# Second layer of a fused kernel: the last two pairs of rows get node buffers of their own, and the last pieces of all four engines stand in written-out orders

**Trace summary.** How to read it: one execution, slowest core, us unless ns; L and a number is a source line. 1 busy time by engine, 2 the same in 40 slices (tenths; PEclk the granted TensorE clock), 3 DMA queues, 4 the chain that set the end, 5 groups by cost and what they waited for, 6 DMA issues and landing times.

```text
span 4088.0 us, 100757 instructions
## 1 busy us (share of the span) xinstructions
PE 4001.1 (98%) x38276; PEld 3410.6 (83%) x38276; DVE 2392.3 (59%) x6184; ACT 2622.6 (64%) x11786; POOL 1930.2 (47%) x2011
## 2 busy tenths in 40 slices
PE   8999999999999999999999999999999999999997
PEld 6888886668888888888888888888888888888886
DVE  5777772025566656666666666666665666666553
ACT  6888881215666666666666666666666666666664
POOL 5888883113444444444444444444444444444443
PEclk9999999999999999999999999999999999999999
DMA  3232214521000000000000000000000000000000
GB/s 104 70 97 70 67 53 138 181 73 35 14 13 16 15 14 14 13 14 17 14 13 13 14 13 13 20 12 12 12 12 12 12 12 12 12 12 12 7 4 9
DMA packets 117866, 129.73 MB, mean 32 GB/s; under 512 B 12006, under 2 KB 110676, under 8 KB 117264
## 3 DMA queue, kind: packets, MB, share of 16 engines
q1 hardware_dynamic: 105648, 109.80, 8.4%
q0 software_dynamic: 6144, 8.43, 0.7%
q10 hardware_dynamic: 5600, 5.07, 0.4%
HBM read 89.68 MB, written 41.94 MB: 32 GB/s over the span
## 4 chain that ended last, share of the span: by engine, by line
PE 76%; DVE 1%; ACT 0%; issue 0%; POOL 0%; POOLq 0%; ACTq 0%
PE c_product L1411 37%; PE c_product L1422 15%; PE c_product L1470 11%; PE c_scores L1460 7%; PE c_product L1493 5%; PE c_product L1481 2%; DVE c_qT L1266 1%; PE c_product L1399 1%; ACT c_probs L1223 0%; PE c_product L1530 0%; ACT c_front_probs L1223 0%; DVE c_nodes L1266 0%; DVE c_neg_max L1275 0%; POOL c_probs L1177 0%; DVE c_nodes L1337 0%
## 5 line engine op out<-in xcount | busy, mean ns | idle before, releaser
L1177 POOL TENSOR_TENSOR c_probs<-c_probs,c_row_inv 128x512 f32<-128x512 f32 x768 | 794.9, 1043 | 1390.4 <-DVE c_row_inv L1278 1384.4
L1223 ACT ACTIVATE c_probs<-c_scores,c_neg_max 128x128 f32<-128x128 f32 x3072 | 1084.3, 407 | 354.0 <-DVE c_neg_max L1275 353.9
L1411 PE MATMUL c_product<-c_nodes,cell_w 128*128 128x256 f32 x4352 | 1067.4, 384 | 4.8 <-DVE c_nodes L1266 3.1
L1411 PEld LDWEIGHTS c_product<-c_nodes,cell_w 128*128 128x128 f32 x4352 | 797.4, 190 | 123.7 <-DVE c_nodes L1266 11.8
L1223 ACT ACTIVATION_READ_ACCUMULATOR c_probs<-c_scores,c_neg_max 128x1 f32 x3072 | 759.3, 247 | 0.0
L1275 DVE TENSOR_REDUCE c_neg_max<-c_scores 128x4 f32<-128x512 f32 x1024 | 658.3, 679 | 169.5 <-PE c_scores L1460 161.7
L1229 ACT COPY c_probsT<-c_product 128x512 f32<-128x512 f32 x768 | 419.8, 600 | 462.2 <-PE c_product L1470 458.2
L1223 ACT ACTIVATE c_front_probs<-c_scores,c_neg_max 128x128 f32<-128x128 f32 x1024 | 364.7, 394 | 170.2 <-DVE c_neg_max L1275 170.2
L1422 PE MATMUL c_product<-cell_w,c_nodes 128*128 128x256 f32 x1792 | 430.3, 381 | 0.0
L432 ACT ACTIVATE a_probs<-a_scores,a_neg_max 128x128 f32<-128x128 f32 x1024 | 361.2, 399 | 83.9 <-DVE a_neg_max L488 83.2
L1470 PE MATMUL c_product<-consts_sb,c_probs 128*128 128x128 f32 x3072 | 404.1, 275 | 5.4 <-POOL c_probs L1177 5.4
(11 more groups left out here) (167 smaller groups left out, 6450.2 us busy)
## 6 DMA issues: line engine op xcount, KB each, us to landing
e_w<-in_L_ffn_w SPq DMA_DIRECT2D x12, 1024.0 KB, 6.2
a_x<-in_x SPq DMA_DIRECT2D x32, 256.0 KB, 2.9
a_ctxT<-in_ctx_pairsT SPq DMA_DIRECT2D x32, 256.0 KB, 3.1
x<-a_x SPq DMA_DIRECT2D x32, 256.0 KB, 2.1
xn<-a_xn SPq DMA_DIRECT2D x32, 256.0 KB, 2.2
c_routed<-xn SPq DMA_DIRECT2D x32, 256.0 KB, 2.7
c_x<-x SPq DMA_DIRECT2D x32, 256.0 KB, 3.1
c_ctxT<-in_ctx_pairsT SPq DMA_DIRECT2D x32, 256.0 KB, 2.8
```

The costliest lines, as they stand in the source:

```text
L1177: nc.gpsimd.tensor_tensor(e, e, rinv[:, i, r].unsqueeze(2).broadcast_to([P, 4, T]), ALU.mult).then_inc(norm_made, 1)
L1223: a = nc.scalar.activation(probs(n)[:, r, k], S[r][:, k], ACT.Exp, bias=nmax[:, i, r, k:k + 1], accum_out=rsum[:, i, r, k:k + 1])
L1411: i = T_.matmul(m[:, u], w[:, k, u * P:(u + 1) * P], src[:, k], start=n == 0, stop=n == last)
```

**Timings so far.**

| of the kernel before | |
|---|---|
| time, median of 3 runs | 4091.06 us |
| profiled execution: time / span | 4089.82 / 4088.0 us |
| TensorE (PE) busy over the span | 4001.1 us (98%) |
| PE busy and granted clock, 3000 to 3200 us | 199.80 of 200 us, 1.00 |
| 3970 to 3990, 3990 to 4010 us | 19.91, 18.94 of 20 us, 1.00 |
| 4030 to 4050 us | 15.44 of 20 us, 1.00 |
| 4050 to 4070 us | 14.32 of 20 us, 0.84 |
| 4070 to 4088 us | 6.19 of 18 us, 0.69 |
| last node of the last job: scores done / fourth normalisation done | 4059.24 / 4067.05 us |
| last node of the last job: its last matmuls (begun 4075.16 us, 1.03 us) end | 4076.19 us |
| end of the last job: its store is issued | 4082.52 us |
| stores of `out`, issue to landing (last four) | 2.1 to 2.3 us |

**Task.**

```python
# x: (64, 128, 256) float32. Layer 0 (cross attention, experts) comes first; then
x = x + L1_xattn(layernorm(x), ctx_768)     # the "front": 16 heads, then h = relu(.. @ W1), h @ W2
x = x + L1_ffn(layernorm(x))                # the "cell": six nodes, then a layernorm

def L1_ffn(inputs):
    nodes = {-1: inputs}
    for c in range(6):
        nsrc = min(c + 1, 5); snode = c - nsrc
        q = ew[c, 0] * (nodes[c - 1] @ We[eq] + be[eq])
        k = ew[c, 1] * (nodes[snode] @ We[ek] + be[ek])
        v = ew[c, 2] * (nodes[snode + nsrc // 2] @ We[ev] + be[ev])
        o = mha(q, k, v, Wq[c], Wk[c], Wv[c], Wo[c])        # 8 heads of 32
        nodes[c] = act_w[c] * o + q                          # the next node needs this one
    return layernorm(nodes[5], ln_g, ln_b)
```

**Patch.** The last five jobs' remaining pieces are taken out of the unfolded orders and appended in four written-out tables (`name:k` is job 32 - k, so `:1` is the last job, `:2` the one before it). The buffers of a node are now chosen by node and job: jobs 0 to 29 as before, all six nodes of job 30 in set 0, all six nodes of job 31 in set 2, which is the front's. The small maxima, sums and reciprocals of the nodes are kept apart for even and odd jobs. The instructions and their shapes stay the same.

```diff
+PE_TAIL = """
+S5:4 f.K:1 f.W2:2 f.Q:1 V5:4 f.Sb0:1 T5.0:4 f.V:1 T5.1:4 f.Txn:2 V2:3 K0:2 f.Tb0.0:1 A5:4 f.Tb0.1:1 Q0:2
...
+A1:1 S2:2 O1:1 V4:3 Q2:1 O3:3 S2:1 K3:2 Q4:3 K3:1 T2.0:2 V2:1 T2.1:2 T2.0:1 S4:3 A2:2 T2.1:1 O2:2 A2:1 Q3:2
+K5:3 S3:2 O2:1 V3:1 Q3:1 V3:2 S3:1 T3.0:2 T3.1:2 K4:2 A3:2 T4.0:3 O3:2 V4:2 T3.0:1 Q4:2 T3.1:1 K4:1 A3:1 S4:2
+T4.1:3 O3:1 K5:2 Q4:1 V4:1 A4:3 S4:1 T4.0:2 O4:3 T4.1:2 K5:1 Q5:3 A4:2 S5:3 O4:2 T4.0:1 V5:2 Q5:2 T4.1:1 S5:2
+A4:1 T5.0:3 O4:1 V5:3 T5.1:3 Q5:1 V5:1 S5:1 A5:3 T5.0:2 T5.1:2 O5:3 A5:2 T5.0:1 O5:2 T5.1:1 A5:1 O5:1
+"""
+ACT_TAIL = """
...
+S5.e0:2 S5.e2:2 V5^:3 T5^2:3 T5^3:3 V5^:1 S5.e0:1 T5^0:2 T5^1:2 T5^3:2 T5^2:2 S5.e1:1 S5.e3:1 S5.e2:1 T5^1:1
+T5^0:1 T5^2:1 T5^3:1
+"""
+POOL_TAIL = """
...
+S5.n1:3 S5.n2:3 S5.n2:2 S5.n0:2 S5.n3:2 S5.n1:2 S5.n0:1 S5.n1:1 e.rs:3 S5.n2:1 S5.n3:1 e.f1:3 e.f2:3 e.rs:2
+e.f1:2 e.f2:2 e.rs:1 e.f1:1 e.f2:1
+"""
...
+    on_pe, on_dve, on_act, on_pool = (ended(tail, order, JOBS) for tail, order in (
+        (PE_TAIL, on_pe), (DVE_TAIL, on_dve), (ACT_TAIL, on_act), (POOL_TAIL, on_pool)))
...
-        nmax, rsum, rinv = (sb(n, [FRONT_NODES + NODES, ROWS, 4]) for n in ("neg_max", "row_sum", "row_inv"))
+        nmax, rsum, rinv = (sb(n, [FRONT_NODES + 2 * NODES, ROWS, 4]) for n in ("neg_max", "row_sum", "row_inv"))
...
-        def group(c):
-            return 0 if c < 3 else 1
+        def home(c, j):
+
+            if j < JOBS - 2:
+                return 0 if c < 3 else 1
+            return 0 if j == JOBS - 2 else 2
...
+        def index_of(n, j):
+            return int(n[4]) if n[0] == "f" else FRONT_NODES + NODES * (j % 2) + int(n[1])
+
+        qTs, kTs, oTs, vs = ([t[:, 0], t[:, 1], f[:]] for t, f in ((qT, qF), (kT, kE), (oT, oF), (va, vE)))
+        prs, pTs = [pr[:, 0], pr[:, 1], prF[:]], [pT[:, 0], pT[:, 1], pTF[:]]
...
```

More of the change, by code:

```diff
@@ L996 @@
 SECOND_ROWS_BEHIND, SECOND_CONTEXT_BEHIND = 13, 15
+PE_TAIL = """
+S5:4 f.K:1 f.W2:2 f.Q:1 V5:4 f.Sb0:1 T5.0:4 f.V:1 T5.1:4 f.Txn:2 V2:3 K0:2 f.Tb0.0:1 A5:4 f.Tb0.1:1 Q0:2
+f.Sb1:1 f.Ab0:1 T2.0:3 O5:4 T2.1:3 K3:3 S0:2 A2:3 f.Tb1.0:1 K1:2 f.Tb1.1:1 O2:3 f.Ab1:1 Q3:3 f.W1b:1 f.W1a:1
+S3:3 f.W2:1 V0:2 T0.0:2 T0.1:2 V3:3 f.Txn:1 Q0:1 K0:1 A0:2 S0:1 O0:2 K1:1 Q1:2 V1:2 T3.0:3 V0:1 T0.0:1 S1:2
+T0.1:1 K4:3 A0:1 T3.1:3 K2:2 O0:1 T1.0:2 Q1:1 T1.1:2 A3:3 S1:1 A1:2 V1:1 O1:2 T1.0:1 V2:2 Q2:2 T1.1:1 K2:1
@@ new lines @@
+A1:1 S2:2 O1:1 V4:3 Q2:1 O3:3 S2:1 K3:2 Q4:3 K3:1 T2.0:2 V2:1 T2.1:2 T2.0:1 S4:3 A2:2 T2.1:1 O2:2 A2:1 Q3:2
[3 more added lines that the diff above has]
+"""
+DVE_TAIL = """
+f.Q^:2 S5.x3:5 Q0^:3 K0^:3 A2^:4 S0.x0:3 S5.i1:5 S0.x2:3 S5.i0:5 S0.x1:3 S5.i2:5 S0.i2:3 S0.i0:3 O2^:4 S5.i3:5
@@ new lines @@
+K3^:4 S0.x3:3 Q3^:4 S0.i1:3 f.x2:1 f.st:1 S3.x0:4 S0.i3:3 S3.x1:4 A5^:5 S3.x3:4 f.K^:2 S3.i1:4 S3.i0:4 O5^:5
+S3.x2:4 K1^:3 A0^:3 S3.i3:4 f.Sb0.x0:2 S3.i2:4 f.Sb0.x3:2 f.Sb0.x1:2 f.Sb0.x2:2 f.Sb0.i0:2 O0^:3 f.Sb0.i1:2
+Q1^:3 f.Sb0.i2:2 A3^:4 S1.x1:3 S1.x0:3 S1.x2:3 S1.x3:3 S1.i1:3 K4^:4 O3^:4 S1.i0:3 S1.i2:3 e.st:5 S1.i3:3
+Q4^:4 S4.x0:4 S4.x2:4 f.Sb0.i3:2 S4.x3:4 S4.x1:4 S4.i0:4 K5^:4 f.V^:2 S4.i2:4 A1^:3 f.Sb1.x0:2 S4.i1:4 S4.i3:4
+f.Sb1.x3:2 f.Ab0^:2 f.Sb1.x1:2 f.Sb1.x2:2 f.Sb1.i3:2 f.Sb1.i0:2 f.Sb1.i1:2 O1^:3 f.Sb1.i2:2 K2^:3 e.nm:5 Q2^:3
@@ new lines @@
+A4^:4 S2.x1:3 S2.x0:3 S2.x2:3 S2.x3:3 O4^:4 f.Ab1^:2 f.x:1 Q5^:4 S2.i0:3 S2.i1:3 f.W1a^:2 f.Tx^:1 f.W1b^:2
+S5.x0:4 S2.i2:3 S5.x3:4 S5.x1:4 f.K^:1 S5.i3:4 f.W2^:2 S5.x2:4 S5.i1:4 S2.i3:3 S5.i0:4 f.Q^:1 f.st3:2
+f.Sb0.x3:1 S5.i2:4 f.Sb0.x1:1 f.Sb0.x0:1 f.nm3:2 f.V^:1 f.Sb0.i3:1 f.Txn^:2 f.Sb0.i0:1 f.Sb0.x2:1 f.Sb0.i1:1
+f.Sb0.i2:1 K0^:2 A5^:4 f.Sb1.x2:1 Q0^:2 f.Sb1.x3:1 f.Sb1.x0:1 f.Sb1.i2:1 f.Sb1.x1:1 f.Ab0^:1 f.Sb1.i0:1 O5^:4
+f.Sb1.i3:1 K3^:3 f.Sb1.i1:1 e.st:4 S0.x0:2 A2^:3 S0.x2:2 S0.x3:2 K1^:2 S0.x1:2 O2^:3 S0.i1:2 f.Ab1^:1 Q3^:3
@@ new lines @@
+e.nm:4 f.W1b^:1 S0.i3:2 S0.i0:2 f.W1a^:1 S3.x1:3 S0.i2:2 S3.x2:3 S3.x3:3 S3.x0:3 f.W2^:1 f.st3:1 f.nm3:1
+f.Txn^:1 Q0^:1 K0^:1 A0^:2 S3.i1:3 S3.i0:3 S0.x2:1 S0.x3:1 S0.x0:1 S0.x1:1 O0^:2 S3.i2:3 S0.i3:1 S0.i2:1 K1^:1
+S3.i3:3 S0.i1:1 S0.i0:1 Q1^:2 S1.x1:2 S1.x0:2 K4^:3 A0^:1 S1.i1:2 S1.i0:2 S1.x3:2 S1.x2:2 K2^:2 S1.i2:2
+S1.i3:2 O0^:1 Q1^:1 S1.x1:1 S1.x3:1 S1.x0:1 A1^:2 S1.i1:1 S1.x2:1 S1.i0:1 A3^:3 S1.i2:1 O1^:2 S1.i3:1 Q2^:2
+K2^:1 A1^:1 S2.x2:2 S2.x0:2 O1^:1 S2.x1:2 S2.x3:2 Q2^:1 S2.i3:2 O3^:3 S2.i1:2 S2.x0:1 S2.i0:2 S2.x1:1 S2.i2:2
@@ new lines @@
+K3^:2 S2.x2:1 S2.x3:1 Q4^:3 S2.i1:1 S2.i0:1 K3^:1 S2.i2:1 S2.i3:1 S4.x2:3 A2^:2 S4.x1:3 S4.x0:3 O2^:2 A2^:1
+S4.x3:3 Q3^:2 S3.x2:2 S4.i0:3 K5^:3 S3.x3:2 S3.x0:2 S3.i2:2 O2^:1 S3.x1:2 S4.i2:3 S4.i3:3 S3.i3:2 S3.i1:2
+Q3^:1 S3.i0:2 S3.x0:1 S3.x3:1 S4.i1:3 S3.x2:1 S3.x1:1 K4^:2 S3.i0:1 A3^:2 S3.i3:1 S3.i1:1 O3^:2 S3.i2:1 Q4^:2
+K4^:1 A3^:1 S4.x3:2 S4.x2:2 S4.x0:2 S4.x1:2 O3^:1 S4.i1:2 S4.i0:2 S4.i2:2 K5^:2 S4.i3:2 Q4^:1 A4^:3 S4.x2:1
+S4.x3:1 S4.x0:1 S4.x1:1 S4.i0:1 S4.i3:1 O4^:3 K5^:1 S4.i1:1 Q5^:3 A4^:2 S5.x3:3 S5.x0:3 S5.x1:3 S5.i3:3 O4^:2
@@ new lines @@
+S5.i0:3 S5.x2:3 S4.i2:1 S5.i1:3 Q5^:2 S5.x0:2 S5.i2:3 A4^:1 S5.x1:2 S5.x3:2 O4^:1 S5.x2:2 S5.i1:2 S5.i2:2
+Q5^:1 S5.i0:2 S5.i3:2 S5.x0:1 A5^:3 S5.i0:1 S5.x2:1 S5.x1:1 S5.x3:1 S5.i1:1 O5^:3 e.st:3 A5^:2 S5.i2:1 S5.i3:1
+e.nm:3 O5^:2 e.st:2 A5^:1 e.nm:2 O5^:1 e.st:1 e.nm:1
+"""
+ACT_TAIL = """
+S2.e0:4 f.Tb1^3:3 S2.e1:4 S2.e3:4 S2.e2:4 T2^0:4 T2^1:4 S5.e1:5 T2^2:4 T2^3:4 V2^:4 S5.e0:5 V5^:5 S5.e2:5
+S5.e3:5 S0.e0:3 S0.e2:3 S0.e1:3 T5^1:5 T5^0:5 T5^2:5 S0.e3:3 T5^3:5 T0^0:3 T0^1:3 V0^:3 S3.e1:4 S3.e0:4 T0^3:3
@@ new lines @@
+S3.e3:4 T0^2:3 S3.e2:4 f.Sb0.e0:2 T3^0:4 f.Sb0.e1:2 T3^1:4 V3^:4 T3^3:4 T3^2:4 f.Sb0.e2:2 f.Sb0.e3:2 f.Tb0^1:2
+f.Tb0^0:2 S1.e1:3 S1.e0:3 S1.e2:3 S1.e3:3 V1^:3 T1^1:3 T1^0:3 S4.e0:4 T1^2:3 T1^3:3 S4.e3:4 S4.e1:4 S4.e2:4
+f.Tb0^2:2 f.Tb0^3:2 V4^:4 f.Sb1.e0:2 f.Sb1.e3:2 f.Sb1.e1:2 T4^1:4 T4^0:4 f.Sb1.e2:2 T4^2:4 T4^3:4 f.Tb1^1:2
+f.Tb1^0:2 f.Tb1^2:2 S2.e1:3 f.Tb1^3:2 S2.e3:3 S2.e0:3 S2.e2:3 S5.e3:4 S5.e0:4 S5.e1:4 S5.e2:4 V5^:4 f.Sb0.e3:1
+T5^1:4 T5^0:4 f.Sb0.e0:1 T5^2:4 f.Sb0.e1:1 T5^3:4 f.Sb0.e2:1 V2^:3 f.Tb0^0:1 f.Tb0^1:1 f.Tb0^2:1 f.Tb0^3:1
@@ new lines @@
+f.Sb1.e2:1 T2^0:3 T2^1:3 f.Sb1.e0:1 f.Sb1.e1:1 f.Sb1.e3:1 T2^2:3 T2^3:3 f.Tb1^0:1 f.Tb1^1:1 f.Tb1^3:1
+f.Tb1^2:1 S0.e3:2 S0.e1:2 S0.e2:2 S0.e0:2 S3.e1:3 S3.e3:3 S3.e2:3 V0^:2 T0^0:2 T0^2:2 T0^1:2 S3.e0:3 T0^3:2
+V3^:3 S0.e3:1 S0.e1:1 S0.e2:1 S0.e0:1 V1^:2 T3^1:3 T3^0:3 V0^:1 T0^1:1 T0^0:1 T0^2:1 T0^3:1 S1.e1:2 S1.e0:2
+T3^3:3 T3^2:3 S1.e2:2 S1.e3:2 T1^0:2 T1^1:2 T1^2:2 T1^3:2 S1.e1:1 S1.e0:1 V1^:1 S1.e2:1 S1.e3:1 T1^0:1 T1^1:1
+V2^:2 T1^3:1 T1^2:1 S2.e0:2 S2.e1:2 V4^:3 S2.e2:2 S2.e3:2 S2.e0:1 S2.e1:1 S2.e2:1 S2.e3:1 T2^0:2 T2^1:2 V2^:1
@@ new lines @@
+T2^3:2 T2^2:2 T2^1:1 T2^0:1 T2^3:1 S4.e1:3 T2^2:1 S4.e0:3 S4.e2:3 S4.e3:3 S3.e2:2 S3.e3:2 S3.e0:2 S3.e1:2
+V3^:1 V3^:2 T3^0:2 T3^1:2 T3^2:2 T3^3:2 S3.e0:1 S3.e3:1 S3.e1:1 T4^0:3 T4^1:3 S3.e2:1 V4^:2 T3^1:1 T3^0:1
+T3^3:1 T3^2:1 T4^3:3 S4.e3:2 S4.e0:2 T4^2:3 S4.e1:2 S4.e2:2 V4^:1 T4^0:2 S4.e3:1 S4.e0:1 T4^1:2 S4.e1:1 T4^3:2
+T4^2:2 S4.e2:1 S5.e3:3 S5.e0:3 S5.e1:3 T4^1:1 T4^0:1 V5^:2 S5.e2:3 T4^2:1 T4^3:1 T5^1:3 S5.e1:2 T5^0:3 S5.e3:2
+S5.e0:2 S5.e2:2 V5^:3 T5^2:3 T5^3:3 V5^:1 S5.e0:1 T5^0:2 T5^1:2 T5^3:2 T5^2:2 S5.e1:1 S5.e3:1 S5.e2:1 T5^1:1
@@ new lines @@
+T5^0:1 T5^2:1 T5^3:1
+"""
+POOL_TAIL = """
+S3.n1:5 S3.n0:5 f.ga:2 S3.n3:5 S3.n2:5 f.Sb0.n1:3 f.Sb0.n0:3 f.Sb0.n2:3 S1.n0:4 S1.n1:4 S1.n2:4 S1.n3:4
+f.Sb0.n3:3 e.rs:6 S4.n1:5 S4.n0:5 S4.n2:5 S4.n3:5 f.Sb1.n2:3 f.b2:3 f.Sb1.n0:3 f.Sb1.n1:3 f.Sb1.n3:3 e.f1:6
+f.rs:2 S2.n2:4 S2.n0:4 e.f2:6 S2.n3:4 S2.n1:4 f.rs3:3 f.ga:1 S5.n0:5 S5.n1:5 S5.n3:5 S5.n2:5 S0.n2:3 S0.n0:3
+S0.n1:3 S0.n3:3 S3.n0:4 S3.n1:4 S3.n2:4 S3.n3:4 f.Sb0.n0:2 f.Sb0.n1:2 f.Sb0.n2:2 f.rs:1 S1.n0:3 S1.n1:3
+S1.n2:3 S1.n3:3 f.Sb0.n3:2 S4.n1:4 S4.n0:4 S4.n3:4 f.Sb1.n0:2 S4.n2:4 e.rs:5 f.Sb1.n3:2 f.Sb1.n1:2 f.Sb1.n2:2
@@ new lines @@
+f.b2:2 S2.n2:3 e.f1:5 e.f2:5 f.x3b:3 S5.n0:4 S5.n1:4 f.rs3:2 S5.n3:4 S5.n2:4 S2.n3:3 f.Sb0.n3:1 f.Sb0.n0:1
+f.Sb0.n1:1 f.Sb0.n2:1 S2.n1:3 S2.n0:3 f.Sb1.n0:1 f.Sb1.n3:1 f.Sb1.n1:1 f.b2:1 f.Sb1.n2:1 S0.n1:2 e.rs:4 e.f1:4
+e.f2:4 S0.n2:2 S0.n0:2 S0.n3:2 f.rs3:1 S3.n1:3 S3.n2:3 S3.n0:3 S0.n1:1 S3.n3:3 S0.n0:1 S0.n3:1 S0.n2:1 f.x3b:2
+S1.n0:2 f.x3b:1 S1.n1:2 S1.n3:2 S1.n2:2 S1.n1:1 S1.n0:1 S1.n3:1 S1.n2:1 S2.n1:2 S2.n0:2 S2.n2:2 S2.n3:2
+S2.n0:1 S2.n2:1 S2.n1:1 S2.n3:1 S3.n2:2 S3.n3:2 S3.n1:2 S3.n0:2 S4.n0:3 S4.n1:3 S3.n0:1 S4.n2:3 S3.n1:1
@@ L999, in phase_second_layer @@
+S3.n3:1 S3.n2:1 S4.n3:3 S4.n2:2 S4.n1:2 S4.n0:2 S4.n3:2 S4.n1:1 S4.n0:1 S4.n3:1 S4.n2:1 S5.n0:3 S5.n3:3
+S5.n1:3 S5.n2:3 S5.n2:2 S5.n0:2 S5.n3:2 S5.n1:2 S5.n0:1 S5.n1:1 e.rs:3 S5.n2:1 S5.n3:1 e.f1:3 e.f2:3 e.rs:2
+e.f1:2 e.f2:2 e.rs:1 e.f1:1 e.f2:1
+"""
 def phase_second_layer(nc, io, scratch, keep, cell, cst, early, out):
@@ L1096, in phase_second_layer, with probs, probsT @@
         rstd_made = [sem(f"rstd_made{i}") for i in range(3)]
-        def group(c):
-            return 0 if c < 3 else 1
+        def home(c, j):
+            if j < JOBS - 2:
+                return 0 if c < 3 else 1
+            return 0 if j == JOBS - 2 else 2
         def node_of(n):
```

(40 more changed lines are left out.)

**After the run.** Run time stayed within half a per cent, down by 0.4%.

| | before | after |
|---|---|---|
| median time (6 runs each) | 4090.26 us | 4074.86 us (4069.07 to 4079.44) |
| profiled execution: time / span | 4089.82 / 4088.0 us | 4072.37 / 4070.6 us |
| PE busy over the span | 4001.1 us | 3991.0 us |
| first store of the output issued | 1188.31 us | 1187.89 us |
| from that store to the end of the span | 2899.7 us | 2882.7 us |

The kernel became faster: after to before is 0.996, interval 0.995 to 0.997, which is 15.4 us by the medians. The traces give a sharper measure. The first layer's time moves by a few us from run to run, so I compare the stretch from the first store of the output to the end: it is 17.0 us shorter (2899.7 less 2882.7).

The account below looks back on a forecast made before the run. The prediction took TensorE to bound the second layer, with room only at the end: 14.7 us to be had less about 2.7 us remaining gives 12 us less, 4079 us, with a range of 4074 to 4088 us.

Parts of the forecast that it names:

- Only the end has room: Second layer: TensorE is busy 199.80 of 200 us from 3000 to 3200 us; only the last job's nodes 4 and 5 can gain.
- The change removes no work: Last jobs: no work goes away; own buffers let jobs 30 and 31 run beside each other and beside job 29.
- the fillers behind the last scores: Last node: about 7.2 us of jobs 29 and 30's pieces against 7.8 us to the fourth normalisation; job 30's projection covers the rest.
- 1 to 3 us of waits remain: Last job's end: 1 to 3 us of waits stay, in the last copies of transposed probabilities and the slower clock in them.
- At most about 14.7 us is to be had: Last job's nodes 4 and 5: 11.1 us of TensorE waits plus 2.2 and 1.45 us of stretched work bound the gain.
- The slower clock: Last 16 transposes and last output projection: stretched by 2.2 and 1.45 us, at a granted clock of 0.69 to 0.84.
- From the last projection on nothing changes, 12 us: After the last projection: still 12 us; stores land in 2.1 us, so the single output buffer hardly delays the three ends.
- In-order queues put new waits at a dozen places: Last five jobs, rival: new 1 us waits on four engines eat the gain, 4093 us; chance of within 0.2% 0.29.

**Why the prediction was right in its mechanism and too small in one term.**

The main cause of the measured outcome: in the kernel before, TensorE stalled for 18.6 us in the last 98 us, nearly all of it in the last two nodes of the last job, because one job alone can't fill the time in which DVE, ACT and POOL make its probabilities, q and nodes; the new orders of the four engines put pieces of jobs 29 and 30 into that time, and 3.0 us of stalls were left. From the first store of the output to the end the kernel took 17.0 us less (2899.7 and 2882.7 us). Putting all pieces of node 5 of jobs 29 and 30 back ahead of the last scores lost 10.7 of these 17.0 us and brought back a wait of 3.63 us and the half clock; 8.5 us of the 10.7 were lost from those scores on, the rest in new waits of the moved pieces. That node 4 and the time ahead of it gave the other half (9.6 us of the gain by the distances between starts) is read from the two traces; no run tested it alone.

- "Only the end has room": right. Up to the 27th of the 32 stores of the output, 3725 us, both traces keep their distance: 0.42 us at the first and 0.41 us at the 27th.
- "The change removes no work", and what counts are the fillers behind the last scores: right. With the buffers alone, orders as before, the kernel took what it took before (1.0003 of its time, interval 0.9994 to 1.0013). With only 4.5 us of fillers, job 29's last context product and projection, put back ahead of the last scores it lost 4.0 us.
- "1 to 3 us of waits remain", in the last copies of transposed probabilities and the slower clock in them: right in size, mostly wrong in place. 1.8 us remain as waits, 3.0 us as stalls. But only 0.78 us of the stalls lie where it was said, in the last context product (1.86 instead of 1.08 us), and the clock did not fall there; the other 2.3 us, with all the waits, lie between 3809 and 3883 us, where the kernel before had no wait.
- "At most about 14.7 us is to be had": this step failed, and with it the size. 17.0 us were had by the traces, 15.4 us by the medians, where 12 were forecast; the time, 4074.86 us, lies at the low end of the range of 4074 to 4088 us. The bound was summed from 11.1 us of waits and 3.65 us of stretched work in two groups. But the view of waits counts only the time in which no matmul is under way. A wait of 0.97 us for a node or for q set the next matmuls back by 1.13 to 1.23 us, one of 0.7 to 0.8 us between node 4's transposes by 0.9 to 1.0 us, and the last context product's stretch (1.92 us where 1.01 is usual) was left out. By the starts, the stalls behind 3990 us are 18.6 us, not 14.7; less the 3.0 us that remained, that is 15.6 us, and stalls too short for that count make up the rest of the 17.0.
- The slower clock was put into the sum as part of the stretched work, rightly as a small part: kept at full clock by throw-away matmuls that fit its waits, the kernel before gained 2.2 us. The 0.69 to 0.84 that the prediction read there are means over 18 and 20 us; in the stretched work itself, 4064 to 4073 us, the granted clock was 0.50.
- "From the last projection on nothing changes, 12 us": right, 11.8 and 11.9 us. The chain that ended last now runs through the stores of jobs 29 and 30, but the one of job 30 lands at 4061.68 us and the last job's rows are ready for the product only at 4062.4 us.
- "In-order queues put new waits at a dozen places", the way to no gain at all: new waits came, but at four places and with 1.8 us in all.

The granted clock of 0.50 in the stretch from 4064 to 4073 us of the kernel before is the lower of the two levels that the Trainium skill gives in "TensorE: Matmul & The Clock Gate" (Part 1: The HAM clock gate), 1.2 and 2.4 GHz; by that page the clock falls when TensorE idles and rises again with work, and the trace agrees: it fell at the idle wait of 3.15 us and was back at 1.00 by 4074 us.

**What to carry to other kernels.**

When a loop over jobs is software-pipelined, look at its last job by itself: there the engine that is almost never idle in the middle (199.80 of 200 us here) can wait for one dependent chain, and pieces of earlier jobs held back can fill it. Buffers of their own earned nothing by themselves here, where every engine issues in a fixed order: with them alone the kernel took 1.0003 of its time before. They only made the new orders legal. Size the room by the starts of the instructions, not by the waits: here the waits showed 11.1 us and the starts 18.6. The written-out orders also cost a little at their beginning: between 3720 and 3990 us the changed kernel lost 1.8 us more than the kernel before.

**What the runs showed of the hardware that was not expected.**

- A busy engine can be an engine at half speed: 8.10 of 9 us busy, at a clock of 0.50, behind one wait of 3.15 us. In all four kernels with such a wait in the last node the clock fell to 0.50: the kernel before (3.15 us), the one with the buffers alone (3.14 us), and the two with all pieces of node 5 of jobs 29 and 30 ahead of the last scores (3.64 and 3.63 us). With the buffers alone it fell only after work had begun again: the transposes started at 4064.81 us, and the clock was 1.00 to 4066 us and 0.50 from 4066.5 to 4072 us. Where matmuls filled the wait it stayed at 1.00, and so it did in the kernel with job 29's last pieces ahead, whose longest wait there was 1.09 us.
- A float32 matmul of the program shows as two records: 13 of 128 x 256 took 5.78 us in 26 records, 0.44 us for each matmul. Whoever sizes fillers from a count of records and codes them as matmuls makes them twice as long, as I did.
- The order of independent rounds on one in-order engine mattered here only without fillers: the reciprocal ahead of the second maximum cost 1.4 us of ACT's time in the last node with no pieces of job 30 in it and none in the filled one. That DVE and ACT take their instructions strictly in order is what the Trainium skill says too ("TensorE: Matmul & The Clock Gate", Architectural detail); the second maximum, whose scores were done by 4052.8 us, started at 4055.16 us, right behind the reciprocal of 4055.07 us, which agrees.
